# One f32 attention pair per batch instead of two, with new instruction orders on every engine

**Profiler page.** One profiled execution on the slowest core, in us unless ns is written; L12 is line 12 of the kernel. 1 busy time (PEld: TensorE's weight loads), 2 busy tenths in 40 slices (PEclk: granted clock), 3 DMA queues, 4 the chain that ended last, 5 costly groups with the idle time before them and its releaser, 6 DMA issues.

```text
span 838.2 us, 12333 instructions
## 1 busy us (share of the span) xinstructions
PE 771.9 (92%) x4193; PEld 659.8 (79%) x4193; DVE 491.4 (59%) x1349; ACT 395.0 (47%) x800; POOL 261.8 (31%) x383
## 2 busy tenths in 40 slices
PE   4894989999999999999979797999999999999998
PEld 3773978889788888988868675888888888888886
DVE  3537879879778778797968548622324443222211
ACT  6436576675676665864756457610313442110100
POOL 2255172764744647634412345100101110000000
PEclk7797998999999999999989999999999999999999
DMA  7010020110011001100101020030000010000011
GB/s 278 1 51 26 2 75 1 51 51 22 30 51 50 23 27 50 50 26 1 51 1 73 28 100 25 2 126 1 1 0 13 26 39 25 1 1 1 0 51 50
DMA packets 24017, 31.05 MB, mean 37 GB/s; under 512 B 1312, under 2 KB 18720, under 8 KB 23968
## 3 DMA queue, kind: packets, MB, share of 16 engines
q1 hardware_dynamic: 23968, 30.41, 10.5%
HBM read 17.83 MB, written 12.58 MB: 36 GB/s over the span
## 4 chain that ended last, share of the span: by engine, by line
PE 65%; issue 12%; POOL 10%; DVE 6%; ACT 4%; SPq 2%; DMA 1%; POOLq 0%; ACTq 0%; DVEq 0%
PE tr L1905 31%; PE side L1703 6%; PE side L1710 6%; PE side L1712 5%; PE tr L1674 3%; PE pv_bank L1813 2%; POOL rstd L324 2%; ACT hn L655 2%; PE tr L1725 2%; PE side L1756 2%; PE tr L1727 1%; PE tr L1726 1%; PE pv_bank L1817 1%; POOL u L522 1%; SPq L374 1%
## 5 line engine op out<-in xcount | busy, mean ns | idle before, releaser
L1905 PE MATMUL tr<-uu_hi,at_lo 128*128 128x512 f32 x384 | 149.9, 390 | 0.0
L1905 PE MATMUL tr<-uu_lo,at_hi 128*128 128x512 f32 x384 | 149.5, 389 | 0.0
L1905 PE MATMUL tr<-uu_hi,at_hi 128*128 128x512 f32 x384 | 149.4, 389 | 0.0
L311 POOL TENSOR_TENSOR lt<-st 128x8 f32<-128x8 f32 x32 | 16.6, 518 | 289.3 <-issue 125.6
L1185 DVE SCALAR_TENSOR_TENSOR tm<-d_row,s_col 128x1024 f32<-128x1024 f32 x64 | 92.1, 1447 | 11.3 <-PE tr L1674 7.8
L774 ACT ACTIVATE uu_hi<-v 128x512 fp32r<-128x512 f32 x32 | 20.2, 632 | 153.1 <-DVE v L1343 153.1
L1194 DVE CUSTOM_DVE_ANT_0 tm<-mask,tm 128x1024 f32<-128x1024 bf16 x64 | 90.3, 1424 | 0.6
L1905 PEld LDWEIGHTS tr<-uu_hi,at_lo 128*128 128x128 f32 x384 | 72.1, 188 | 14.9
L1905 PEld LDWEIGHTS tr<-uu_lo,at_hi 128*128 128x128 f32 x384 | 72.1, 188 | 14.9
L1905 PEld LDWEIGHTS tr<-uu_hi,at_hi 128*128 128x128 f32 x384 | 72.1, 188 | 14.8
L1343 DVE TENSOR_TENSOR v<-tr,v 128x512 f32<-128x512 f32 x32 | 22.1, 691 | 104.2 <-PE tr L1905 104.2
(11 more groups left out here) (159 smaller groups left out, 1684.3 us busy)
## 6 DMA issues: line engine op xcount, KB each, us to landing
a_nat<-in_adj SPq DMA_DIRECT2D x8, 512.0 KB, 8.0
x_scratch<-xa SPq DMA_DIRECT2D x8, 512.0 KB, 4.6
xb<-x_scratch SPq DMA_DIRECT2D x8, 512.0 KB, 3.3
x_scratch<-xb SPq DMA_DIRECT2D x8, 512.0 KB, 2.7
xg<-x_scratch SPq DMA_DIRECT2D x8, 512.0 KB, 5.2
out<-xg SPq DMA_DIRECT2D x16, 256.0 KB, 2.3
xc<-in_x SPq DMA_DIRECT2D x7, 512.0 KB, 3.9
tm<-in_x SPq DMA_DIRECT2D x1, 512.0 KB, 11.3
```

The source lines that it names most:

```text
L1905: last = nc.tensor.matmul(ring[n % 4][:, :], w[:, j, i * P:(i + 1) * P], m[:, j, :], start=(j == 0 and w is at_lo), stop=(j == T - 1 and m ...
```

**Old kernel.**

| what | value |
|---|---|
| median of 3 runs | 840.54 us (839.52 to 841.03) |
| the profiled execution's own time | 840.07 us |
| its span | 838.2 us |
| mean granted TensorE clock | 0.971 |
| TensorE matmul busy | 771.9 us (92%) |
| TensorE weight loads busy | 659.8 us (79%) |
| VectorE busy | 491.4 us (59%) |
| ScalarE busy | 395.0 us (47%) |
| GpSimd busy | 261.8 us (31%) |

**Computes.**

```python
h = relu(layernorm(x)); x = x + D^-1/2 (adj + I) D^-1/2 h @ W0.T + b0               # L0
h = relu(layernorm(x)); x = x + softmax(mask(leaky(e_src + e_dst))) @ (h @ w1)      # L1: attention
h = relu(layernorm(x)); x = x + ((si + sj + adj*w_r + g_b) @ h) @ W2 + bias2        # L2
h = relu(layernorm(x)); x = x + sum_k (adj^k @ h) @ W3[k], k = 0..3                 # L3: Chebyshev, order 3
```

**Patch.** The number of whole pairs per batch goes from two to one. The loop runs over two batches instead of three, cut at another point of the period, and the lists of all engines and of the side banks are new. They come from a scheduler that takes VectorE and GpSimd to exclude each other. `copy_s` gets one more wait. The diff is cut to its core: the settings, and the lists of TensorE, VectorE, ScalarE and GpSimd in the loop. The fill and the drain are reordered in the same manner.

```diff
-WHOLE = (PAIRS - 2, PAIRS - 1)
+WHOLE = (PAIRS - 1,)
-LOOP_FROM, LOOP_TO = 2, B - 3
+LOOP_FROM, LOOP_TO = 2, B - 4
 SIDE_BANK = {"BT0": 1, "BT1": 0, "D0": 1, "D1": 0, "L0p0": 0, "L0p1": 1, "L0w0": 0, "L0w1": 1, "L2p0": 1, "L2p1": 0,
-             "L2w0": 1, "L2w1": 0, "h1_0": 0, "h1_1": 0, "h1_2": 0, "hT0": 1, "hT1": 1}
+             "L2w0": 1, "L2w1": 0, "h1_0": 0, "h1_1": 1, "h1_2": 0, "hT0": 0, "hT1": 1}
             @for_batches
             def copy_s(b):
+                wait(dve, leaky_done, T * b)
                 dve.wait_ge(*drained("h1_2", b))
# GpSimd
             def iteration(t):
-                u2_low(t - 1)
-                coefficients(t + 3, 0)
-                coefficients(t + 2, 1)
-                bias_xb(t - 1)
-                g_low(t + 3)
-                bias_xc(t + 3)
-                h1_low(t + 1)
                 coefficients(t, 2)
+                u2_low(t)
+                coefficients(t + 3, 1)
+                coefficients(t + 4, 0)
+                bias_xb(t)
+                g_low(t + 4)
+                h1_low(t + 2)
+                bias_xc(t + 4)
# ScalarE
             def iteration(t):
+                exponential(t, 2)
+                pt_high(t, 1)
+                evacuate_av(t - 1, 1)
+                exponential(t, 3)
                 split_h1(t)
                 copy_h1(t)
-                exponential(t, 1)
-                exponential(t, 2)
-                evacuate_av(t - 1, 1)
-                pt_high(t, 1)
                 evacuate(t + 2, "L0p", 0, ot0)
                 evacuate(t + 1, "hT", 1, h1t)
...
# VectorE
             def iteration(t):
+                invert_sums(t - 1)
+                combine_moments(t - 2)
+                node_scores(t - 2, 1)
+                pt_low(t - 1, 4)
+                pt_low(t - 1, 5)
+                add_hw(t - 2)
+                residual2(t - 2, 0)
+                residual2(t - 2, 1)
+                leaky(t, 2)
+                leaky(t, 3)
+                leaky(t, 4)
+                split_g(t + 2)
+                pt_low(t, 0)
                 score(t, 2)
-                residual1(t - 1, 0)
                 leaky(t, 5)
...
# TensorE
             def iteration(t):
+                rows_out(t + 1, "L0w", "L0p", 0, ot0, w0t)
+                l0_propagate(t + 1, 1, 1)
+                l1_project(t, 0)
+                l1_project(t, 1)
+                turn_p(t - 1, 3)
+                rows_out(t + 1, "L0w", "L0p", 1, ot0, w0t)
+                attend(t - 1, 0)
...
+                turn_p(t - 1, 6)
+                turn_p(t - 1, 7)
+                rows_out(t - 2, "L2w", "L2p", 1, ot2, w2r)
+                turn_p(t, 0)
+                attend(t - 1, 2)
+                l1_turn(t + 1, 0)
+                attend(t - 1, 3)
+                turn_p(t, 1)
                 turn_back(t - 1, 0)
                 l0_propagate(t + 2, 0, 0)
-                turn_p(t, 1)
                 l0_propagate(t + 2, 0, 1)
                 l1_turn(t + 1, 1)
                 turn_p(t, 2)
-                rows_out(t + 2, "L0w", "L0p", 0, ot0, w0t)
+                turn_back(t - 1, 1)
                 l0_propagate(t + 2, 1, 0)
-                turn_back(t - 1, 1)
...
```

More of the change, by code:

```diff
@@ L437, in drain @@
             def drain():
+                load_x(B - 1)
+                store_x1(B - 2)
+                store_x3(3)
+                load_x1(4)
                 store_x1(B - 1)
@@ L815, in fill @@
                 exponential(0, 1)
+                evacuate(1, "hT", 1, h1t)
+                exponential(0, 2)
+                pt_high(0, 0)
+                exponential(0, 3)
+                copy_h1(0)
                 split_h1(0)
-                exponential(0, 2)
                 evacuate(2, "L0p", 0, ot0)
[L819 to L823, removed]
                 exponential(0, 4)
                 pt_high(0, 1)
+                exponential(0, 5)
                 evacuate(2, "L0p", 1, ot0)
+                stage_h1(1, 0)
                 stage_h1(1, 1)
@@ L905, in iteration @@
                 spread_d(t + 1, 1)
+                read_moments(t - 1)
                 pt_high(t, 5)
-                read_moments(t - 1)
-                evacuate_av(t, 0)
[L909 to L913, removed]
+                exponential(t, 7)
+                apply_norm(t + 2, 1)
+                evacuate(t - 1, "L2p", 0, ot2)
+                spread_hw(t - 1)
+                exponential(t + 1, 0)
+                evacuate_av(t, 0)
+                evacuate(t - 1, "L2p", 1, ot2)
                 pt_high(t, 6)
                 pt_high(t, 7)
-                evacuate(t - 1, "L2p", 1, ot2)
                 apply_norm(t + 3, 0)
@@ L919, in iteration @@
                 pt_high(t + 1, 0)
+                exponential(t + 1, 1)
             def drain():
-                exponential(B - 3, 1)
+                exponential(4, 2)
+                evacuate_av(3, 1)
+                pt_high(4, 1)
+                exponential(4, 3)
+                copy_h1(4)
+                split_h1(4)
+                exponential(4, 4)
+                evacuate(B - 2, "L0p", 0, ot0)
+                evacuate(B - 3, "hT", 1, h1t)
+                pt_high(4, 2)
+                exponential(4, 5)
@@ new lines, in drain @@
+                evacuate(B - 2, "L0p", 1, ot0)
+                stage_h1(B - 3, 0)
+                stage_h1(B - 3, 1)
+                apply_norm(3, 2)
+                pt_high(4, 3)
+                spread_d(B - 3, 0)
+                stage_h1(B - 3, 2)
+                exponential(4, 6)
+                pt_high(4, 4)
+                spread_d(B - 3, 1)
+                apply_norm(B - 2, 1)
+                read_moments(3)
+                exponential(4, 7)
+                pt_high(4, 5)
+                evacuate(3, "L2p", 0, ot2)
@@ new lines, in drain @@
+                exponential(B - 3, 0)
+                spread_hw(3)
+                evacuate_av(4, 0)
+                evacuate(3, "L2p", 1, ot2)
+                pt_high(4, 6)
+                pt_high(4, 7)
+                apply_norm(B - 1, 0)
+                evacuate(B - 2, "hT", 0, h1t)
+                exponential(B - 3, 1)
+                pt_high(B - 3, 0)
+                pt_high(B - 3, 1)
+                exponential(B - 3, 2)
+                evacuate_av(4, 1)
+                exponential(B - 3, 3)
@@ L924, in drain @@
+                copy_h1(B - 3)
                 split_h1(B - 3)
[L925 to L928, removed]
                 evacuate(B - 1, "L0p", 0, ot0)
+                evacuate(B - 2, "hT", 1, h1t)
+                exponential(B - 3, 4)
                 pt_high(B - 3, 2)
[L931 to L934, removed]
@@ L935, in drain @@
-                exponential(B - 3, 4)
                 exponential(B - 3, 5)
                 evacuate(B - 1, "L0p", 1, ot0)
+                stage_h1(B - 2, 0)
+                pt_high(B - 3, 3)
+                stage_h1(B - 2, 1)
                 apply_norm(4, 2)
-                stage_h1(B - 2, 1)
                 spread_d(B - 2, 0)
-                pt_high(B - 3, 4)
                 stage_h1(B - 2, 2)
@@ L944, in drain @@
                 spread_d(B - 2, 1)
+                pt_high(B - 3, 4)
+                read_moments(4)
+                exponential(B - 3, 7)
+                apply_norm(B - 1, 1)
                 pt_high(B - 3, 5)
-                read_moments(4)
                 spread_hw(4)
-                exponential(B - 3, 7)
+                exponential(B - 2, 0)
                 evacuate(4, "L2p", 0, ot2)
                 evacuate_av(B - 3, 0)
-                exponential(B - 2, 0)
                 evacuate(4, "L2p", 1, ot2)
@@ L1378, in fill @@
                 residual0(1, 1)
+                make_mask(7)
                 norm_stats(1, 1)
                 copy_s(0)
-                make_mask(6)
                 leaky(0, 0)
                 score(0, 0)
+                leaky(0, 1)
                 split_g(2)
-                leaky(0, 1)
+                leaky(0, 2)
+                leaky(0, 3)
                 score(0, 1)
-                leaky(0, 2)
                 score(0, 2)
-                leaky(0, 3)
                 leaky(0, 4)
                 score(0, 3)
-                residual0(2, 0)
-                score(0, 4)
-                leaky(0, 5)
-                pt_low(0, 0)
-                score(0, 5)
-                make_mask(7)
-                pt_low(0, 1)
+                leaky(0, 5)
+                score(0, 4)
+                score(0, 5)
+                pt_low(0, 0)
+                pt_low(0, 1)
+                residual0(2, 0)
                 leaky(0, 6)
                 score(0, 6)
+                leaky(0, 7)
                 residual0(2, 1)
-                leaky(0, 7)
+                pt_low(0, 2)
+                score(0, 7)
+                pt_low(0, 3)
                 norm_stats(2, 1)
-                pt_low(0, 2)
-                pt_low(0, 3)
+                copy_s(1)
                 norm_stats(3, 0)
-                score(0, 7)
-                copy_s(1)
```

(209 more changed lines are left out.)

410 lines of the change are left out of this document (182 added, 228 removed), and 21 rows, old and new, of tables (DRAIN_STEPS, FILL_STEPS).

**Estimate beforehand.** The prediction took TensorE to bound the kernel where the change acts. From 840.5 us it took 3.8 for the product, added 1.5 for subtractions and took 1.3 for the orders: 836.9 us, predicted as 837, range 829 to 845.

**After the run.** The edit saved 2.5% of the run time.

The change makes the kernel faster by much more than forecast: 820.0 us (819.16 to 820.49) against 840.78 us measured beside it, a ratio of 0.9754 (0.9737 to 0.9771). The profiled execution has a span of 818.7 us instead of 838.2 us.

What follows compares the result with a forecast made beforehand.

Steps and rivals of the forecast that it cites:

- the new orders: Fill and drain: the reordered lists gain 1.3 us from waits an order can reach, uncertain in both directions.
- 17 us of waits: Fill: TensorE stands idle 17 us of 85 us, named as waits that an order can reach.
- The gain in the loop: Loop: no gain from the orders; the waits they can reach were placed in the fill and the drain.
- TensorE setting the period: Loop: TensorE, busy 53.25 of 55 us at full clock, bounds the kernel, so a shorter product should shorten the loop.
- VectorE's longer work hidden: Loop: two more subtractions take VectorE from 43.2 to about 45.7 us of a 54.5 us period, hidden behind TensorE.
- waits of 8.5 us for GpSimd's low part: Drain: TensorE waits 8.5 us for GpSimd's low part, named as a wait that an order can reach.
- The product's price: TensorE, batches 0 to 6: a split pair for an f32 pair saves 0.54 us per batch, 3.8 us in all.
- the charge beside it: Fill and drain: the added VectorE subtractions, 1214 ns each, cost 1.5 us.
- The rival in the prediction: Fill and drain: added subtractions fall into the chain leaky, score, exponential, transpose; about 844 us; chance of slower 0.24.

**Why the prediction was wrong.**

**The main cause of the gain is the new orders, and this is the step that failed: the prediction gave them 1.3 us.** With them alone, and two f32 pairs as before, the kernel took 823.7 us against 840.1 us: 16.4 us of the 20.8. The profiles, which show 15.7 us of it, put 7.2 us ahead of the end of batch 1, 4.8 us into the three steady periods of the loop, 1.6 us into the batch behind them and 2.1 us between there and L3. TensorE's idle time fell from 66.3 to 51.1 us, and its work hardly changed (771.9 to 771.4 us). The prediction had named the fill as a place where an order can gain, 17 us of waits, and gave it too little. The gain in the loop it put at nothing.

**Why it put the loop at nothing.** TensorE was busy 53.25 of 55 us at full clock, and the prediction read this as TensorE setting the period, with VectorE's longer work hidden. Under the old orders it did not set it. With one f32 pair and the old orders TensorE worked 0.45 us less in the same 55 us and idled 0.45 us more; three periods took 165.1 us in place of 165.8, where 1.6 us should have been saved. The 1.75 us that TensorE idled in every period were the visible end of chains that go through VectorE, GpSimd and ScalarE and come back once per batch. After the change TensorE idles 0.11 us in 55 us, and the mean period fell from 55.3 to 53.7 us by the orders and to 53.1 us with the shorter product. In the drain the waits of 8.5 us for GpSimd's low part are gone, but others came, and all idle time from batch 5 to L3 fell only from 19.7 to 17.0 us.

**The product's price held, the charge beside it depends on the orders.** The prediction took 0.54 us per batch for the split pair in place of the f32 pair, 3.8 us in all, and charged 1.5 us for the added subtractions in the fill and the drain: 2.3 us net. With the new orders kept and the f32 pair put back, three steady periods grew by 1.8 us, 0.6 us each, and the kernel took 823.7 us against 820.0 us. These 3.7 us are net of the subtractions and uncertain by some 2.6 us. TensorE waited 6.3 us for low parts in the changed kernel and 2.4 us with the f32 pair put back, and its idle time as a whole was only 0.6 us longer. With the old orders and one f32 pair the added subtractions held TensorE's transposes up for 10.2 us outside the loop, where they had held it for 1.5, and the kernel became slower, 845.7 against 840.1 us. There the charge was far too small. Their place in the old lists was chosen by hand, and no other place was tried.

**How the orders do it in the loop.** Two things are seen in the traces. First, the chain of the third norm (VectorE's statistics of `xb`, ten small operations of GpSimd, the norm on ScalarE) comes earlier against TensorE's work: its coefficients came 2.8 us behind the start of the batch's first attention product before and come 3.9 us ahead of it after. Second, it is shorter: 3.6 us in place of 6.0 us, as GpSimd's small operations take 0.2 us when clear and about 1.1 us when VectorE runs a `leaky` or `score` step. Of VectorE's and GpSimd's recorded time, 13.1 us (491.4 to 478.3) and 18.8 us (261.8 to 243.0) are gone with the new orders alone and the same number of operations. That the chain must be early was shown by moving its statistics later in the new orders in three periods: its coefficients then came 4.3 us behind that start, TensorE waited about 5 us per period for a low part behind it in VectorE's list, and the kernel took 843.0 us, the whole gain lost. That a short chain is not enough was shown in the old orders: reordering VectorE cut it from 6.0 to 3.6 us, and the kernel took 844.3 us, as ScalarE now waited 2.78 us for the last `leaky`; with that wait removed too, TensorE's gap behind the copy of `h1` was gone, and the period was still 54.9 us and the time 841.0 us. What ended last there was a second chain through GpSimd (the coefficients of the other two norms, the bias on `xb`, VectorE's `add_hw`, the residual of L2).

**The same second chain after the change.** The bias on `xb` ended 25.1 us behind the start of the first attention product before (229.82 to 204.72) and ends 22.3 us behind it after (220.12 to 197.80), and the residual of L2 stands right behind `add_hw`, without the two `leaky` steps between them. It ends 26.0 us behind that start in place of 31.3 us. I read from this that the new orders shortened both chains below TensorE's own work per batch, about 52.9 us, and only then did TensorE set the period and the shorter product show. This is argued and not shown: that the second chain must be short was not tried by itself in the new orders.

**The rival in the prediction** (the added subtractions fall into the chain from `leaky` and `score` over the exponential to the transposes in the fill and drain, about 844 us) is close to what happens with the old orders: 845.7 us, with 10.2 us of waits for low parts. With the orders of the change it did not come about.

**What stays open.** No run explains the 7.2 us that the orders gain before the end of batch 1: all reordered runs changed the loop and, in one, the first batch of the drain. In the loop, the shares of the earlier chain, of the fewer collisions and of the new assignment of the side banks were not separated: each of the waits that was taken away in the old orders made another take over, and the side banks were not changed by themselves.

**What to carry to other kernels.**

A busy share of 97% does not say that an engine sets the period of a loop. Look for an idle time that comes back at the same step of every period, follow the chain of waits from it once around, and compare the period with the engine's own work: here 55.3 against 53.5 us. A cut in the busy engine's work is worth little until that chain is the shorter one (0.7 us of 1.6 here), and taking away one wait of it helps only if the next chain is shorter as well. Look at the fill in the same way: it held the largest part of this gain. When engines take each other's time, order their steps so that short operations on a chain do not fall under long ones that exclude them.

**What the runs showed of the hardware.**

Some steps of VectorE and GpSimd hold each other up, and the time a step stands still is inside its recorded duration, not in the idle time ahead of it. An operation of GpSimd on 128x8 took 0.20 us clear and 1.06 to 1.29 us under a VectorE step that reads two operands from SBUF (`leaky`, `score`). Under the subtraction that reads PSUM and SBUF it took 0.20 us. The other way round, a `leaky` step that takes 1.28 us was recorded with 3.39 us, behind a `g_lo` of GpSimd that began 0.05 us ahead of it and ran 2.36 us (old orders with the chain cleared and the copy of `h1` moved forward). The Trainium skill, SBUF — State Buffer, section "Who interferes with whom", says that a VectorE instruction with two SBUF inputs contends with a GpSimd instruction that reads SBUF, and that issue order decides which of two blocks. This case's traces agree, in both directions: 1.06 to 1.29 us in place of 0.20, and 3.39 us in place of 1.28. GPSIMD Engine Reference of the Trainium skill, section "Specifications", names the same condition, and the subtraction from PSUM, with one input in SBUF, bears it out at 0.20 us.

In the loop the granted clock was lower only behind the longer gaps of TensorE. With gaps of 1.75 us per period (the kernel before) it stayed at 2.4 GHz. Behind gaps of about 2.3 us (old orders, the chain cleared of `leaky` and `score`) it was at 1.2 GHz in two periods of three, here around one of them (columns: the stretch and its length in us, busy time and instructions of TensorE, its weight loads, VectorE, ScalarE and GpSimd, granted clock, DMA share, GB/s; a clock of 1.00 is 2.4 GHz and 0.50 is 1.2 GHz):

```profile
206.00:211.00 5.00, 3.21 (x29) 2.97 (x28) 4.85 (x11) 2.22 (x7) 0.44 (x1) 1.00 0.63 210
212.00:215.00 3.00, 3.00 (x17) 3.00 (x16) 2.92 (x22) 3.00 (x6) 2.11 (x6) 0.50 0.02 5
216.00:220.00 4.00, 4.00 (x26) 3.17 (x25) 3.83 (x8) 0.00 (x0) 3.84 (x4) 1.00 0.00 0
```

With gaps of about 5 us (late statistics) it was lower in all three periods. So an idle microsecond in a busy stretch can cost more than itself: these three periods grew by 21.8 us in all, and their waits were 15.1 us.
